# Two attentions and two FFNs on one core: the loops of VectorE, ScalarE and GpSimd written out

**Trace summary.** How to read it: one execution, slowest core, us unless ns; L and a number is a source line. 1 busy time by engine, 2 the same in 40 slices (tenths; PEclk the granted TensorE clock), 3 DMA queues, 4 the chain that set the end, 5 groups by cost and what they waited for, 6 DMA issues and landing times.

```text
span 2021.7 us, 47063 instructions
## 1 busy us (share of the span) xinstructions
PE 1852.2 (92%) x13817; PEld 1031.5 (51%) x13817; DVE 1371.4 (68%) x4161; ACT 1162.5 (58%) x2671; POOL 601.5 (30%) x891
## 2 busy tenths in 40 slices
PE   6799898989988989999999999999999999999988
PEld 3233232323323456666666666665666666666643
DVE  6788787877835766666666676676676676676755
ACT  5357676767764356565565565565565565565622
POOL 7412222222222233332333333332333233332311
PEclk9779999999989999999999999999999999999999
DMA  4401101011100011010010010010010010010011
GB/s 118 140 7 37 42 22 41 25 37 35 31 21 27 37 55 39 22 36 28 21 37 27 21 40 23 21 42 21 21 42 21 21 42 21 21 42 21 21 36 45
DMA packets 61877, 71.14 MB, mean 35 GB/s; under 512 B 8098, under 2 KB 50882, under 8 KB 61734
## 3 DMA queue, kind: packets, MB, share of 16 engines
q1 hardware_dynamic: 61318, 68.49, 11.0%
q10 hardware_dynamic: 416, 1.25, 0.2%
HBM read 36.84 MB, written 11.56 MB: 24 GB/s over the span
## 4 chain that ended last, share of the span: by engine, by line
PE 47%; issue 10%; DVE 7%; ACT 1%; POOL 1%; DVEq 0%; POOLq 0%; ACTq 0%
PE ps L1610 13%; PE ps L1634 13%; PE ps L1621 11%; PE ps L1586 5%; DVE room L1500 4%; PE ps L1590 3%; PE ps L1598 2%; DVE probsT L1518 1%; ACT probsT L1463 0%; POOL x_normT L1018 0%; DVE b_neg_max L1504 0%; ACT room L1452 0%; PE ps L1210 0%; PE ps L1214 0%; DVE room L1094 0%
## 5 line engine op out<-in xcount | busy, mean ns | idle before, releaser
L1420 POOL TENSOR_SCALAR room<-room,b_rden 128x768 f32<-128x768 f32 (+7 forms) x512 | 376.4, 748 | 824.7 <-DVE b_rden L1508 824.4
L1500 DVE CUSTOM_DVE_ANT_0 room<-ps,band 128x768 f32<-128x768 f32 (+7 forms) x512 | 387.0, 756 | 213.4 <-PE ps L1610 161.9
L1452 ACT ACTIVATE room<-room,b_neg_max 128x768 f32<-128x768 f32 (+7 forms) x512 | 397.8, 777 | 108.3 <-DVE b_neg_max L1504 100.3
L670 DVE TENSOR_REDUCE row_max<-ps 128x1 f32<-128x512 f32 (+4 forms) x768 | 376.5, 549 | 99.6 <-PE ps L741 97.8
L1621 PE MATMUL ps<-identf,room 128*128 128x128 f32 x2304 | 361.9, 282 | 49.1 <-DVE probsT L1518 47.1
L626 ACT ACTIVATE probs<-ps 128x512 f32<-128x512 f32 (+3 forms) x768 | 328.4, 503 | 128.4 <-PE ps L751 123.7
L1621 PEld LDWEIGHTS ps<-identf,room 128*128 128x128 f32 x2304 | 265.1, 142 | 255.2 <-issue 124.9
L1463 ACT COPY probsT<-ps 128x512 f32<-128x512 f32 (+3 forms) x384 | 203.4, 530 | 298.9 <-PE ps L1621 298.8
L1610 PE MATMUL ps<-pair_qk 64*128 64x512 f32 (+3 forms) x1536 | 324.4, 527 | 6.3 <-DVE b_max L1500 4.1
L751 PE MATMUL ps<-stack 64*128 64x512 bf16 (+3 forms) x768 | 212.6, 340 | 51.0 <-ACT probs L626 49.7
L572 POOL TENSOR_SCALAR_AFFINE_SELECT probs<-probs 128x256 f32<-128x256 f32 x256 | 104.5, 408 | 404.5 <-ACT probs L626 399.1
(11 more groups left out here) (175 smaller groups left out, 1744.8 us busy)
## 6 DMA issues: line engine op xcount, KB each, us to landing
batch_xT<-x_normT SPq DMA_DIRECT2D x33, 512.0 KB, 3.0
band<-bias_rows_dram SPq DMA_DIRECT2D x64, 128.0 KB, 2.1
stack<-qk_parts_dram SPq DMA_DIRECT2D x64, 96.0 KB
qk_parts_dram<-room SPq DMA_DIRECT2D x6, 768.0 KB, 5.0
stack<-qk_parts_dram SPq DMA_DIRECT2D x64, 64.0 KB
bias_rows_dram<-bias_rows_once_dram SPq DMA_DIRECT2D x16, 192.0 KB, 3.8
w_pair<-L_attn_b_Wq SPq DMA_DIRECT2D x33, 64.0 KB, 1.9
w_pair<-L_attn_b_Wk SPq DMA_DIRECT2D x33, 64.0 KB, 1.9
```

Source lines behind the costliest of these rows:

```text
L670: ins = dve.reduce_max(mx[:, kind, (h % 2) * 2 + h // 2, qt:qt + tiles], src, AX.X)
L1420: pool.tensor_scalar(p, p, rden[:, t % SLOTS, h:h + 1], 1.0, ALU.mult, ALU.mult).then_inc(norm_done, 1)
L1452: act.activation(p, p, ACT.Exp, bias=mneg[:, t % SLOTS, h:h + 1], scale=1.0 / HD_B, accum_out=den[:, t % SLOTS, h:h + 1]).then_inc(exp_don ...
L1500: dve.tensor_tensor_reduce(out=sc[:, slot, h, 0:w], in0=psS[h][:, 0:w], in1=band[par][:, h, T - w:T], scale=1.0, scalar=LOW, op0=ALU.add, ...
```

**Timings so far.**

| what | value |
|---|---|
| median of 3 runs | 2024.59 us (2019.39 to 2025.11) |
| the profiled execution's own time | 2023.39 us |
| its span in the profile | 2021.7 us |
| TensorE (PE) busy | 1852.2 us, 92% |
| VectorE (DVE) busy | 1371.4 us, 68% |
| ScalarE (ACT) busy | 1162.5 us, 58% |
| GpSimd (POOL) busy | 601.5 us, 30% |
| chain that ended last | PE 47%, issue 10%, DVE 7%, ACT 1%, POOL 1% |
| PE L1621 (transposes of the probabilities) idle before, for DVE L1518 | 47.1 us |
| instructions in the trace | 47063 |

**Task.**

```python
x = x + attn_a(layernorm(x))   # 16 heads of 8, rope, causal softmax
x = x + ffn(layernorm(x))      # 128 -> 384 -> 128, silu(gate) * up
x = x + attn_b(layernorm(x))   # 16 heads of 64, causal softmax, relative bias
x = x + ffn(layernorm(x))      # the same weights again

# attn_b
logits = (q @ k.T + causal + pos_bias) / 64
out = softmax(logits) @ v      # then @ Wo + bo
```

**Change tried.** The loops (`Fori`) of VectorE, ScalarE and GpSimd become Python loops while the program is built, so each iteration has instructions of its own, with constants in place of register values. In `ffn` the helper `run` serves all engines, so there the loops of TensorE and the DMA queue go too. In both attentions TensorE and the DMA queue keep their loops: `run` in `bias_attention` stays for them.

```diff
# rope_attention, GpSimd
-            with pool.Fori(1, UNITS - 1) as u:
+            for u in range(1, UNITS - 1):
                 zero_above(u, False)
...
# rope_attention, ScalarE
-            with act.Fori(0, (UNITS - 4) // 3) as v:
-                for k in range(3):
-                    half(v * 3 + (k + 1), (k + 1) % 3, False, True)
+            for u in range(1, UNITS - 3):
+                half(u, u % 3, False, True)
...
# rope_attention, VectorE
-            with dve.Fori(0, (UNITS - 4) // 3) as v:
-                for k in range(3):
-                    half(v * 3 + (k + 1), False)
+            for u in range(1, UNITS - 3):
+                half(u, False)
...
# ffn, all engines
     def run(body):

         def numbered(eng):
-            for n in range(2):
-                body(n, n)
-            with eng.Fori(0, (NC - 4) // 2) as v:
-                for k in range(2):
-                    body(v * 2 + (k + 2), k)
-            for n in range(NC - 2, NC):
+            for n in range(NC):
                 body(n, n % 2)
         return numbered
...
# bias_attention
+        def run_straight(body):
+            for i in range(ITERS):
+                body(i, i % 2, i == 0, i + 1 < ITERS)
...
-            run(pool, body)
+            run_straight(body)
...
-            run(act, body)
+            run_straight(body)
...
-            run(dve, body)
+            run_straight(body)
```

**Effect.** New time over old: 0.950, so faster.

The changed kernel takes 1920.64 us (median of 4 runs, 1917.62 to 1924.35), the kernel before 2024.63 us: a ratio of 0.950, 95% interval 0.947 to 0.952, or 104 us less.

What follows compares the result with a forecast made beforehand. The prediction took TensorE, busy 92% of the span, to set the pace. Gains of 57 us (second attention) and 12 us (first attention) summed to 69 us: 2024.6 - 69 = 1956 us, range 1943 to 1980 us.

Steps and rivals of the forecast that it cites:

- TensorE sets the pace: Whole kernel: TensorE is busy 92% of the span, so removing other engines' loops pays only where they make TensorE wait.
- each of 14 jumps back of VectorE's loop costs TensorE 4.04 us: Second attention: scores steps are 39.73 us across a jump, 35.69 us inside a trip; losing 14 jumps gains 57 us.
- Inside a trip nothing is gained: Second attention: the gain was counted only at jumps, against the 35.69 us step inside a trip.
- 12 us in the first attention: ScalarE's three jumps back at 3.4 us make 10 us; 12 us taken because the unit after a jump is slower too.
- TensorE's own jump, in the loop that it keeps, may come out as slow: Once VectorE no longer is slow, TensorE's kept loop may lose part of the gain; this makes the range's upper end.
- Straight code is fetched ahead: Second attention: the first iteration's straight code and a trip's two iterations show no jump-like gap, so straight code should be prefetched.
- The case for a slower kernel: Three engines' longer programs fetched late: 2.5 us stalls in 32 iterations and 16 units, 120 us, about 2075 us; slower: chance 0.03.

**Why the kernel is faster, and by more than forecast.**

**The main cause is the code of VectorE's loop in the second attention, which was fetched anew in every trip.** A fetch is a transfer of a piece of code by a DMA queue of its own. A trip of two iterations brought five fetches of 8 KB (40 in 600 us). At a jump back VectorE stood 2.7 us, did two reciprocals, and stood 2.2 us again; three of the five fetches came there, the first two just after it fell idle each time (at 1215.9 and 1218.5 us of the trace, VectorE idle from 1215.3 and 1218.3 us). With 40 instructions without effect put ahead of that loop, and every loop and register value kept, no code was fetched in 600 us, the jump no longer showed, and the kernel took 1952.0 us in place of 2021.4 us. So 69 of the 104 us are not the price of a loop, but of where this loop happened to begin in the code. Writing the program out removes it as well: with VectorE's program of the second attention alone written out the kernel took 1944.4 us in place of 2020.8 us. Fetching costs little where no engine stands for it: the written-out programs fetched 27 pieces in 600 us with steps of 34.99 us; with only VectorE's loop of the second attention put back into them, in trips of six iterations, 37 came, and a jump cost TensorE 0.65 us.

The page "Advanced Engine Details and Errata" of the Trainium skill, section "ISA Cache", gives 32 KB of instruction cache to each engine and 128 KB to TensorE. Nothing here speaks against it: TensorE's loop, with over 700 recorded instructions to a trip, needed no fetch in those 600 us. But for VectorE the size alone does not decide. A trip of its loop has 314 recorded instructions; written out, two iterations have 228 and fetched 14 KB (15 pieces of 8 KB in 600 us), so an estimate for the loop is 14 x 314 / 228 = 19 KB, well under the page's 32 KB. Still 40 KB came in each trip of before, and nothing after the shift. A loop that lies across four pieces, with a fifth fetched ahead, would fit this, as 32 KB hold four; which pieces came no run shows, so how the place decides is argued and not shown. The same section's line of 16 KB is not what the trace shows for these fetches: 0.33 MB in 40 packets is 8 KB each.

**The forecast by steps.**

- *TensorE sets the pace, and other engines' loops pay only where they make it wait.* Right: ScalarE's and GpSimd's loops in the second attention cost nothing once VectorE's was gone (steps of 34.99 us with theirs still in place), and the first FFN's transposes, seven chunks from first to last, took 73.9 us before and 73.4 us after.
- *The second attention: each of 14 jumps back of VectorE's loop costs TensorE 4.04 us, 57 us in all.* Right in size: a step, the time from one iteration's scores to the next one's, was 39.9 us on average across the 14 jumps and 35.7 us inside a trip, so 59 us went there. But it is the fetch of code behind the jump that cost it, not the jump: shifted by 40 instructions, the same jump cost nothing that shows (every step 35.33 us).
- *Inside a trip nothing is gained: 35.69 us was taken for the step of straight code.* This is the step that failed. The forecast put it at nothing without a reason. After, each step is 34.99 us, 0.70 us less; over the loop's 29 steps that makes 20 us. About half of it, 35.69 to 35.33 us, went with the shift alone; the other 0.34 us, 10 us in all, went only with the loop. That part fits the instructions that work out register values, but no run shows it by itself: fixing one computed address gained 13.4 us with as many fetches as before, 0.48 us a step inside a trip and so more than 0.34 us, but it moved code as well. So the split between the two is not exact.
- *12 us in the first attention.* Too small by the same omission. Its three jumps cost 13 us against the 30.46 us of a unit inside a trip (33.86 and 31.41 us for the two units at each jump), as forecast, but straight units take 29.92 us, 0.54 us less, and twelve of them make another 6.5 us. By the trace the units gained 18.9 us. With ScalarE's program of that attention alone written out the kernel took 2000.0 us in place of 2021.4 us, with all three engines' written out 2004.3 us in place of 2020.8 us: it is ScalarE's loop. In the trace of before two pieces of code came while ScalarE stood 3.44 us at a jump (at 335.9 and 336.5 us; it stood until 338.64 us), so these stalls look like fetches too, but a shift of ScalarE's code was not tried.
- *TensorE's own jump, in the loop that it keeps, may come out as slow.* It did not: steps of 34.99 us, odd and even.
- *Straight code is fetched ahead.* It is: 27 fetches in 600 us of after, with a step 0.35 us longer now and then. The case for a slower kernel, a stall in every iteration, did not come about.

In sum: 57 + 12 were forecast; 59 + 20 in the second attention and 13 + 6 in the first were found, 98 us. So 26 of the 35 us that the forecast missed are what straight code gains inside a trip. Of the rest, 5.9 us of the profiled spans lie between the end of the first attention and the second. There TensorE's granted clock was 0.85 from 556 to 613 us before, and 1.00 after. The kernel with only VectorE's second-attention program written out, which has the first attention's loops of before, also had 1.00 in that place (559 to 616 us), so those loops alone do not bring that fall, and it is not counted as gained by the change. The two parts written out one at a time gained 76.4 us (VectorE's second attention) and 16.5 us (the first attention), 93 of the 104 us; where the other 11 us come from no run shows.

**The clock made each wait dearer.** At a jump of before TensorE stood 2.74 us, and the granted clock was 0.79 in the 4 us from there and 0.85 in the next 6 us; the levels are 1.2 and 2.4 GHz. Over the second attention it was 0.97 before and 1.00 after, and the same 9296 matmuls were busy 1143.8 and 1113.2 us. The page "TensorE: Matmul & The Clock Gate" of the Trainium skill, section "HAM oscillation — how this bites in real kernels", tells of a kernel that waits for a transfer, for longer than here, at every turn of its loop, and whose matmuls start at the lower clock behind each wait. The trace agrees: four transposes took 1.11 us in place of 0.6 us behind the wait.

**What to carry to other kernels.**

Where a profile shows an engine idle for "issue" at a loop's first instructions, look at the instruction queue's fetches per trip: here the loop whose code stayed in place fetched nothing in 600 us, and its jump did not show. Before a program is written out, a few instructions without effect ahead of the loop can show whether its place in the code is the cost; here one shift, of 40 instructions, was tried. And when a loop is priced, the step inside a trip is not the floor: straight code took 0.70 us less of 35.69 us here.

**What the runs showed of the hardware that was not expected.**

- A shift of VectorE's code by 40 instructions was worth 69 us (ratio 0.967): all five fetches of a trip went, not only the one behind the second stall.
- A jump into code that must be fetched cost TensorE 0.65 us where VectorE stalled once (2.5 us) and 4.2 us on average where it stalled twice (2.7 and 2.2 us). With one stall the granted clock stayed at 1.00 through the second attention (725 to 1830 us):

```profile
725.00:1830.00 1105.00, 1094.03 (x9138) 724.32 (x9138) 774.81 (x2696) 683.13 (x1563) 367.50 (x502) 1.00 0.09 30
```

- Straight programs of VectorE, ScalarE and GpSimd together fetched less code than the loop of VectorE that did not stay in place: 27 pieces of 8 KB in 600 us against 40.
